# Two chained 16-channel cross mixes: column tables copied by TensorE through PSUM, base added in them, 28 shared pairs instead of 40

### What is the reference?

```python
wI  = w + eye(16)
ret = einsum('BGMTS,GMN->BGNTS', x, wI)
hq  = einsum('BGMTS,BTGIM->BGITS', x, qw1);  ret += einsum('BGITS,BTGIM->BGMTS', hq, qw2)
hk  = einsum('BGMTS,BSGIM->BGITS', x, kw1);  ret += einsum('BGITS,BSGIM->BGMTS', hk, kw2)
ret += x * qdd[row T] + x * kdd[column S]
```

### What does the change do?

- A piece of a column table is laid out over the partitions by lane, and `base` is added in it, not in the row tables.
- The column table of a step goes from its piece to a PSUM bank by two matmuls of 64 rows, 64 columns out and 256 elements with a 0/1 matrix (`choose`). The tables of `own` have a bank of their own, those of `swap` use the seventh bank of `prod`, which the column phases and the last row groups then do not use. Before a send TensorE waits for the spread of the step before.
- `save`, `load_columns`, the DRAM tensor, `k_table` and the two `first` items go. `outer` holds 100 pairs, so that 9 chunks of the next tile fit.
- A load of x in the row stages waits for the load two before it.
- GpSimd builds the row tables of tile 0 first, and the remaining pieces after them.

```diff
-SHARED_PAIRS = 40
+SHARED_PAIRS = 28
 BANKS = 7
+TABLE_BANK = BANKS - 1
+LENDING = 24
-DIRECT = 2
+TABLE_ROUND = {"own": 1, "swap": 2}
-MAKES = {4: 2, 8: 3, 12: 4, 16: 5}
+MAKES = {4: 1, 8: 2, 12: 3, 16: 4}
...
+    for some in rounds:
+        for group in some:
+            tile, ph, n = group
+            lent = ph[0] == "k" or n + Q_LAG * (ph == "q1") >= LENDING
+            b = min(range(BANKS - lent), key=lambda b: -1 if last_in_bank[b] is None else place[last_in_bank[b]])
+            bank_of[group], before_in_bank[group], last_in_bank[b] = b, last_in_bank[b], group
...
-        "dve": [("piece", (0, 0)), ("first", 0)] + [
-            ("rows", (0, layer, r)) for r in by_vector for layer in range(LAYERS)],
+        "dve": [("piece", (0, 0))] + [("rows", (0, layer, r)) for r in by_vector for layer in range(LAYERS)],
...
-        k_table = sb("k_table", [P, LAYERS, STEPS, M, STEP])
+        k_pieces = sb("k_pieces", [P, LAYERS, BLOCKS, M, STEP])
+        choose = sb("choose", [P, LANES, M, LANES])
...
-            if kind == "rows":
+            if kind == "piece":
                 eng.wait_ge(base_ready, 1)
                 eng.tensor_tensor(diag, diag, base_sb[:, layer, :].rearrange("p (o n) -> p o n", o=1).broadcast_to(
                     [P, STEP, M]), ALU.add).then_inc(summed[b], 1)
...
-                        load_x(tile + 1, coming[n], coming[n - 1] if n else None)
+                        load_x(tile + 1, coming[n], coming[n - 2] if n > 1 else None)
...
-            save(act, 0)
-            load_columns(act, 0, "k0", 0, DIRECT, STEPS // 2)
-            load_columns(act, 0, "k0", 1, STEPS // 2, STEPS)
...
+            def send_tables(asked):
+
+                for stream, at in asked:
+                    tile, ph, s = streams[stream][at]
+                    if s == 0 or at == 1:
+                        need(*built_by("piece", (LAYER[ph], TILES[tile][1])))
+                    if at:
+                        need(*filled_by(stream, at - 1))
+                    if stream == "swap":
+                        need(*evac_wait(lent_after[tile]))
+                for half in range(HALVES):
+                    for stream, at in asked:
+                        tile, ph, s = streams[stream][at]
+                        step, layer = step_of(tile, ph, s), LAYER[ph]
+                        rows = slice(piece_half(layer, step) * HALF, (piece_half(layer, step) + 1) * HALF)
+                        cols = slice(half * HALF, (half + 1) * HALF)
+                        last = pe.matmul(lent_table(stream)[cols].rearrange("p n r -> p (n r)"),
+                                         choose[rows, step % LANES, :, :].rearrange("p m o -> p (m o)"),
+                                         k_pieces[rows, layer, TILES[tile][1], :, :].rearrange("p n r -> p (n r)"),
+                                         start=True, stop=True)
+                        if half == HALVES - 1:
+                            last.then_inc(tabled[stream], 1)
+
+            def next_tables(some):
+
+                asked = []
+                for tile, ph, n in some:
+                    stream = stream_of(ph)
+                    if n % STEP_GROUPS == TABLE_ROUND[stream]:
+                        at = streams[stream].index((tile, ph, n // STEP_GROUPS)) + 2
+                        if at < len(streams[stream]) and streams[stream][at][1][0] == "k":
+                            asked.append((stream, at))
+                return asked
```

More of the change, by code:

```diff
@@ L75, in build @@
     place = {group: at for at, group in enumerate(g for some in rounds for g in some)}
+    by_place = list(place)
+    bank_of, before_in_bank, last_in_bank = {}, {}, {b: None for b in range(BANKS)}
+    for some in rounds:
[4 more added lines that the diff above has]
+            bank_of[group], before_in_bank[group], last_in_bank[b] = b, last_in_bank[b], group
+    lent_after = {}
+    for tile in range(len(TILES)):
+        lent_after[tile] = max((g for g in place if g[0] <= tile and bank_of[g] == TABLE_BANK), key=place.get)
     def finished(tile, ph, n):
@@ L80, in bank @@
     def bank(tile, ph, n):
-        return place[tile, ph, n] % BANKS
+        return bank_of[tile, ph, n]
     def evacuated(tile, ph, n):
@@ L113, in first_matrix, with step_of, piece_half @@
         return SIDE - STEP * (s + 1) if backwards(tile, ph) else STEP * s
+    def step_of(tile, ph, s):
+        return first_matrix(tile, ph, s) // STEP
+    def piece_half(layer, step):
+        return step // LANES if layer == 0 else HALVES - 1 - step // LANES
     pieces = [(0, 0), (1, 0), (0, 1), (1, 1)]
@@ L117, in build @@
     items = {
-        "dve": [("piece", (0, 0)), ("first", 0)] + [
-            ("rows", (0, layer, r)) for r in by_vector for layer in range(LAYERS)],
[L120 to L123, removed]
+        "dve": [("piece", (0, 0))] + [("rows", (0, layer, r)) for r in by_vector for layer in range(LAYERS)],
+        "pool": [("rows", (0, layer, r)) for r in range(STEPS) if r not in by_vector for layer in range(LAYERS)] + [
+            ("piece", piece) for piece in pieces[1:]] + [
             ("rows", (s, layer, r)) for s in range(1, LANE_SETS) for r in range(STEPS) for layer in range(LAYERS)],
@@ L155, in build @@
         factors = {"dve": early_part("factors").rearrange("p (i r f) -> p i r f", i=DEPTHS["dve"], r=STEP), "pool": pool_factors}
-        columns = nc.dram_tensor("columns", [LAYERS, BLOCKS, HALVES, M, SIDE * M], F32).ap()
+        both_m = early_part("both_m").rearrange("p (h m) -> p h m", h=HALVES)
+        half_ident = early_part("half_ident")
         prod = ctx.enter_context(nc.psum_tensor("prod", [P, BANKS, UNITS, P], F32))
-        mask = ctx.enter_context(nc.psum_tensor("mask", [P, LANES], F32))
+        own_table = ctx.enter_context(nc.psum_tensor("own_table", [P, UNITS * P], F32))
+        mask = own_table[:, M * STEP:M * STEP + LANES]
         base_loaded = sem("base_loaded")
@@ L173, in build @@
         built = {b: sem(f"{b}_built") for b in items}
-        saved = [sem(f"saved{i}") for i in range(LAYERS * BLOCKS)]
-        k_loaded = [[sem(f"k_loaded{layer}_{part}") for part in range(2)] for layer in range(LAYERS)]
+        half_ident_ready = sem("half_ident_ready")
+        choose_ready = sem("choose_ready")
+        tabled = {s: sem(f"{s}_tabled") for s in streams}
         filled = {s: {b: sem(f"{s}_filled_{b}") for b in ("dve", "act", "pool")} for s in streams}
@@ L187, in filled_by @@
             return filled[stream][b], sum(spreader(stream, o) == b for o in range(at + 1))
[L189 to L197, removed]
         def built_by(kind, what):
@@ L230, in products, with tables_until, table_wait, lent_table @@
             return v.rearrange("p t (a w) -> p a t w", w=SB)
[L232 to L240, removed]
+        def tables_until(stream, at):
+            return sum(ph[0] == "k" for _, ph, _ in streams[stream][:at + 1])
+        def table_wait(eng, stream, at):
+            tile, ph, s = streams[stream][at]
             if ph[0] == "q":
                 eng.wait_ge(*built_by("rows", (TILES[tile][0], LAYER[ph], s)))
-            elif (tile, ph) == (0, "k0") and s < DIRECT:
-                eng.wait_ge(*built_by("first", s))
-            else:
-                part = first_matrix(tile, ph, s) * 2 // SIDE
-                eng.wait_ge(k_loaded[LAYER[ph]][part], k_loads(tile) * 16)
+            else:
+                eng.wait_ge(tabled[stream], tables_until(stream, at))
+        def lent_table(stream):
+            bank = own_table[:, :] if stream == "own" else prod[:, TABLE_BANK, :, :].rearrange("p t c -> p (t c)")
+            return bank[:, :M * STEP].rearrange("p (n r) -> p n r", n=M)
         def table_of(tile, ph, s):
-            return (q_table if ph[0] == "q" else k_table)[:, LAYER[ph], first_matrix(tile, ph, s) // STEP, :, :]
+            if ph[0] == "q":
+                return q_table[:, LAYER[ph], s, :, :]
+            return lent_table(stream_of(ph))
         def ready_to_spread(eng, stream, at):
-            table_wait(eng, *streams[stream][at])
+            table_wait(eng, stream, at)
             if at >= RINGS:
@@ L256, in ready_to_spread, with spread_all @@
                 eng.wait_ge(multiplied, finished(tile, ph, (s + 1) * STEP_GROUPS - 1))
-        def spread_all(stream, at, of_e):
+        def spread_all(stream, at):
+            of_e = mask if streams[stream][at][1][0] == "q" else same_e[:, :]
             shape = [P, M, LANES, STEP]
@@ L261, in spread_all @@
                     table_of(*streams[stream][at]).rearrange("p (n o) j -> p n o j", o=1).broadcast_to(shape),
-                    of_e[:, :].rearrange("p (a e b) -> p a e b", a=1, b=1).broadcast_to(shape), ALU.mult)
+                    of_e.rearrange("p (a e b) -> p a e b", a=1, b=1).broadcast_to(shape), ALU.mult)
         def factors_there(b, i):
-            dmas = [{"first": HALVES, "piece": 1, "rows": 1}[items[b][o][0]]
+            dmas = [{"piece": HALVES, "rows": 1}[items[b][o][0]]
```

(87 more changed lines are left out.)

43 lines of the change are left out of this document (3 added, 40 removed).

### What does the profiler show before the change?

How to read it: one execution, slowest core, us unless ns; L and a number is a source line. 1 busy time by engine, 2 the same in 40 slices (tenths; PEclk the granted TensorE clock), 3 DMA queues, 4 the chain that set the end, 5 groups by cost and what they waited for, 6 DMA issues and landing times.

```text
span 410.8 us, 18312 instructions; the slowest of 8 cores (396.5 to 410.8 us)
## 1 busy us (share of the span) xinstructions
PE 325.3 (79%) x8248; PEld 313.6 (76%) x8248; DVE 262.6 (64%) x355; ACT 242.4 (59%) x510; POOL 126.1 (31%) x162
## 2 busy tenths in 40 slices
PE   7739889775959489687987769998966686999991
PEld 7638789775948488586977659997965686999991
DVE  5249759771647358487585567884864565995771
ACT  1125457772837355397895465896966445997430
POOL 1648879863000008688600002870000000000000
PEclk9979999996988989699998999889999898999998
DMA  7999967766499998665099997644599983002988
GB/s 173 286 263 309 279 147 200 205 153 187 120 256 280 310 297 162 226 192 169 18 247 321 323 324 218 178 120 155 155 290 320 320 254 109 5 3 73 275 240 238
DMA packets 82733, 86.28 MB, mean 210 GB/s; under 512 B 10464, under 2 KB 77024, under 8 KB 82656
## 3 DMA queue, kind: packets, MB, share of 16 engines
q1 hardware_dynamic: 81024, 83.78, 71.0%
q10 hardware_dynamic: 1632, 1.34, 1.3%
HBM read 50.50 MB, written 34.60 MB: 207 GB/s over the span
## 4 chain that ended last, share of the span: by engine, by line
PE 59%; DMA 17%; issue 12%; SPq 6%; POOL 2%; DVE 2%; POOLq 0%
PE prod L615 59%; DMA outer<-x_tiles 10%; DMA out_tiles<-outer 4%; DMA pool_factors<-q_factors 3%; SPq L318 2%; SPq L383 1%; SPq L371 1%; DVE outer L537 1%; SPq L398 1%; DVE ring_own L507 1%; POOL pool_factors L290 1%; POOL pool_factors L292 0%; POOL pool_factors L294 0%; POOL q_table L306 0%; POOL pool_factors L299 0%
## 5 line engine op out<-in xcount | busy, mean ns | idle before, releaser
L615 PE MATMUL prod<-outer,ring_own 64*64 64x128 f32 x4096 | 272.7, 289 | 41.7 <-issue 26.9
L615 PEld LDWEIGHTS prod<-outer,ring_own 64*64 64x64 f32 x4096 | 258.9, 187 | 50.9 <-issue 37.3
L615 PE MATMUL prod<-inner,ring_swap 64*64 64x128 f32 x4096 | 268.7, 288 | 33.6 <-issue 21.6
L615 PEld LDWEIGHTS prod<-inner,ring_swap 64*64 64x64 f32 x4096 | 257.6, 187 | 35.9 <-issue 28.4
L537 DVE TENSOR_TENSOR outer<-prod,outer 128x512 f32<-128x512 f32 x128 | 86.8, 689 | 73.4 <-PE prod L615 64.0
L570 ACT ACTIVATE inner<-prod 128x512 f32<-128x512 f32 x128 | 73.1, 596 | 92.4 <-PE prod L615 92.2
L537 DVE TENSOR_TENSOR inner<-prod,inner 128x512 f32<-128x512 f32 x128 | 84.8, 687 | 44.4 <-PE prod L615 42.1
L570 ACT ACTIVATE outer<-prod 128x512 f32<-128x512 f32 x128 | 71.5, 591 | 48.7 <-PE prod L615 48.1
L553 ACT ACTIVATE ring_swap<-k_table,same_e 128x256 f32<-128x256 f32 x128 | 54.4, 499 | 10.8 <-PE prod L615 10.8
L290 POOL TENSOR_TENSOR pool_factors<-pool_factors 128x512 f32<-128x512 f32 x32 | 34.4, 1074 | 82.5 <-DMA pool_factors<-q_factors 70.8
L553 ACT ACTIVATE ring_swap<-q_table,same_e 128x256 f32<-128x256 f32 x124 | 52.7, 499 | 0.0
(11 more groups left out here) (21 smaller groups left out, 18.0 us busy)
## 6 DMA issues: line engine op xcount, KB each, us to landing
outer<-x_tiles SPq DMA_DIRECT2D x64, 512.0 KB, 7.8
out_tiles<-outer SPq DMA_DIRECT2D x128, 256.0 KB, 5.4
pool_factors<-q_factors SPq DMA_DIRECT2D x28, 280.0 KB, 5.5
k_table<-columns SPq DMA_DIRECT2D x10, 512.0 KB, 6.4
outer<-q_factors SPq DMA_DIRECT2D x4, 280.0 KB, 12.7
pool_factors<-k_factors SPq DMA_DIRECT2D x3, 280.0 KB, 6.3
columns<-k_table SPq DMA_DIRECT2D x6, 128.0 KB, 4.8
k_table<-columns ACTq DMA_DIRECT2D x1, 512.0 KB, 11.7
```

The lines of the kernel that those rows point to most:

```text
L615: last = pe.matmul(prod[there * HALF:(there + 1) * HALF, bank(*group), j, :], ring[stream][rows, at % RINGS, :, :, one - first_matrix(tile ...
```

### How fast was the old version?

| | us |
|---|---|
| median of 2 runs | 413.98 (411.71 to 416.25) |
| profiled execution, slowest core | 412.64, span 410.8 |
| spans of the 8 cores | 396.5 to 410.8 |
| TensorE busy | 325.3 (79%) |
| VectorE busy | 262.6 (64%) |
| ScalarE busy | 242.4 (59%) |
| GpSimd busy | 126.1 (31%) |
| DMA | 86.28 MB, mean 210 GB/s |

### What did the forecast say?

Compute was taken to bound the row phases, transfers the boundary stages and first load. Savings of 16.5 + 6 + 5 + 4, some 31 us, minus 11 us of costs gave about 20 us: 394 us, range 379 to 409.

### Faster or slower?

Run time went up by 1.2%.

| | before | changed |
|---|---|---|
| median, us | 413.98 (10 runs) | 416.3 (11 runs) |
| ratio | 1 | 1.0115 (95%: 1.0074 to 1.0156) |
| span of the profiled slowest core, us | 410.8 | 412.4 |
| TensorE / VectorE / ScalarE / GpSimd busy, us | 325.3 / 262.6 / 242.4 / 126.1 | 339.1 / 258.3 / 239.1 / 104.2 |
| DMA, MB | 86.28 | 78.65 |

What follows compares the result with a forecast made beforehand.

Steps and rivals of the forecast that it cites:

- First stage, about 4 us from tables that are not loaded: First load: with column tables, two factor loads and two saves gone, some 4 us come off.
- TensorE's idle time in the boundary stages is waiting for transfers, and 22.5 us of it go: Boundary stages: DMA at 0.93 to 0.95 of its share, TensorE idle 11 to 16 us; savings 16.5 + 6 us.
- the table loads alone (6 of the 22.5 us): Boundaries: ten further 512 KB loads go with the column tables, 2 to 4 us off each of two boundaries.
- Three more early chunks take 5.5 us off each boundary stage: Three boundary stages: 1.57 MB moved into row phases, at 280 to 290 GB/s, takes 5.5 us off each.
- the floor near 40 us: Boundary stages: ScalarE, busy 29.60 of 36 us in a row phase, keeps them from going below about 40 us.
- TensorE's in-order waits cost 3 us: Sends: TensorE waiting in order for spreads of four times 499 ns, and one bank fewer, costs 3 us.
- The forecast's own rival: Sends wait for ScalarE's spread, banks run dry, 40 sends cost 1 us or more each: about 423 us; slower 0.09.
- The sends, TensorE's copies of the column tables, cost about 8 us after hiding: TensorE: 40 sends at 0.4 us make 16 us, half of it in idle time.
- The forecast's lower bound of 0.15 us a send: Sends: 256 columns twice cost 0.15 us if quadrants overlap, 0.6 to 1.2 us if not.
- Two loads under way suit the row stages, since six in single file take 47 us: Row phases: one load takes 7.8 us; six in file take 47 us, longer than the phase, nine in twos about 35.
- 5 us back from table waits in tile 0: Tile 0: 5 us expected back from waits for tables.

### Why was the prediction wrong?

Forecast was 394 us, 20 us faster; measured was 416.3 us, 1.15% slower. The main cause is that the change brought two costs, each 7 us by the medians and 10 us by the ratios, that ate what the transfers gave: TensorE's waits in its own order for a spread (sending the tables one round later gives 409.24 us) and the second x load under way in the row stages (back to one: 408.56 us). With both repaired and all else of the change kept, the kernel takes 396.68 us, a ratio to before of 0.942.

- *First stage, about 4 us from tables that are not loaded.* The size was right: it went from 58.9 to 55.1 us. No run separates the tables from the other changes in that stage.
- *TensorE's idle time in the boundary stages is waiting for transfers, and 22.5 us of it go.* This reading failed in part. Over the three boundary stages the mean core of the kernel before waited 17.0 us for x, only 1.5 of them in the first, and 17.2 us for issue. After the change the waits for x were gone and 15.5 us of the waits for issue were still there. What the table loads alone (6 of the 22.5 us) were worth, no run shows.
- *Three more early chunks take 5.5 us off each boundary stage.* The worth was near that: with six early in place of nine, the boundaries were 3.8 to 5.7 us longer and the whole 10.5 us slower. But the stages against the kernel before changed by only +1.7, -1.4 and -1.5 us, because the sends and their waits took the room: a step that no transfer held back went from about 4 to 5.5 us, so eight steps are 44 us before any transfer holds one back. The forecast set the floor near 40 us.
- *TensorE's in-order waits cost 3 us.* This step failed. They were 26 us on core 0, and with the tables sent one round later the whole is 7.1 us shorter. The forecast sized the wait by ScalarE's spread of four times 499 ns and gave it 3 us in all, which is little only if TensorE runs rounds ahead of the evacuations. The trace shows the reverse: a round takes TensorE 0.9 us and VectorE idles between evacuations of 0.69 us. So a VectorE spread of 1.22 us, placed behind the last evacuation, cannot be through when TensorE has ended one more round, and the wait of 1.1 us stands in the path of every step that nothing else holds back. The forecast's own rival, that each send makes TensorE wait until the table before is spread, had this mechanism, but it named ScalarE and banks that run dry; on core 0 the sends waited 24.0 us for VectorE's spreads and 2.1 us for ScalarE's. Nor did the wait cost its full size: of the 14.0 us that it took in the boundary stages, 7.3 us came back as waits for issue when it was removed.
- *The sends, TensorE's copies of the column tables, cost about 8 us after hiding.* Near: with 60 of 64 sends left out the kernel takes 400.05 us, 16.2 us less, and 7.1 of that is the wait. Four quadrant matmuls for both streams take about half a microsecond together. The forecast's lower bound of 0.15 us a send was too low: it took the page's count for matmuls of the program, and the page has two for each (256 for the 128 matmuls of the 64 sends).
- *Two loads under way suit the row stages, since six in single file take 47 us.* This step failed as well, and for both of its halves. The 7.8 us of one load was the median over all stages; in the row stages single loads followed each other every 4.2 us, and nine fitted in 39 us, the stage having 41. The trace of the kernel before had this already: on its core 2 the six loads of one row stage, one behind the other, took 30 us and not 47. And two at a time filled the DMA engines: in one stretch of 5 us they were 1.01 busy while TensorE worked 2.18 us. TensorE's issue waits in row stages 1 and 2 were 7.3 and 5.3 us (mean of the cores), 4.2 and 2.1 us with one load under way, and the two stages together 90.9 and 82.3 us. In the kernel before, a second load alone cost 1.28%.
- *5 us back from table waits in tile 0.* Not seen: row stage 0 went from 42.2 to 44.2 us.

What an issue wait is here: instructions come by DMA, in packets of 16,384 bytes (the row "q8 instruction: 67, 1.10 MB" of the page), about one every 5 us. In the kernel with both repairs, all 120 gaps of over 1 us on TensorE between the first load and the last phase, counted over the 8 cores, end within 1.8 us after such a packet has landed; packets at that rate would do so by chance for about 43. With only the sends later it is 154 of 156. The changed kernel and the kernel before give the control: of their gaps without a releaser, 113 of 113 and 113 of 113 end so, but of the changed kernel's gaps put down to VectorE's spreads only 31 of 105 (35 by chance), and of the kernel before's put down to loads of x only 20 of 67 (22 by chance). So the issue waits are instruction supply. The Trainium skill, page "Runtime: NRT & Kernel Launch", section "Instruction fetch mechanics", has the refill in 16 KiB blocks of 256 instructions through a queue of the sequencer's own, which agrees with the packets; it calls the cost mostly hidden, and there the measurement differs and decides: these waits come to some 38 us on the slowest core of the repaired kernel.

What stays open: why a fetch is late when two loads are queued. The Trainium skill, page "DMA: Bandwidth & Descriptors", section "Queues, rings and completion order", says that each engine takes turns among its queues, a whole packet at a time. No run here tells a late turn from slow memory. The middle steps of the boundaries stay at 5 to 8 us even without sends. In the kernel with both repairs these stages were 46 to 47 us long, where eight of its unhindered steps of 4.6 us are 37 us; issue waits there were 7.9 to 8.3 us a stage, most of the difference. Open too is whether both repairs together really give more than the two alone, 19.6 against 14.8 us: the excess is hardly larger than the intervals.

### What carries over to other kernels?

Before placing new work in an engine's order, find who paces the round: an engine whose consumers idle between its results is the pacer, and any wait put in its order stands in the path of every round behind it, so ask for a result at least one round later than its producer can give it. Take a transfer's duration from the stage it will run in, not from the page's median. And keep the transfers of a stage that is bound by TensorE as even as the stage allows: the bytes were nearly free (row stages 0 to 2 took 126.4 us with nine loads one behind the other, against 122.4 us with six in the kernel before), the burst was not (135.1 us with two under way).

### What did the runs show of the hardware?

- Instruction supply is a real cost for a TensorE stream of 8,504 matmuls, as the page counts them, with as many weight loads: 35 to 49 us of issue waits in spans of 393 to 412 us, on the slowest cores of the changed kernel and of those with either or both repairs. They went with both transfers and a dense stream: in the changed kernel they were 5.3 to 7.3 us in each row stage with loads, 0.4 us in the one without (0.09 of the DMA share), and none in the last phase, where DMA is at 0.82 but one stream asks for 16 matmuls a us, against 28 in the row stage without loads.
- Two streams on four quadrants of 64x64 take nearly the time of one stream on two, for twice the work: in the kernel before, a step of four rounds took 3.65 us in the last phase, with one stream, and 3.9 to 4.1 us at the start of the boundaries, with two.
- ScalarE spreads a table from PSUM a little faster than from SBUF: 479 against 499 ns for 128x256.
